# An adaLN block with a mixture of experts: other places for side tasks, the residual on VectorE, and another order in the expert tile

### What does this kernel compute?

```python
mod = (silu(c) @ wmod).reshape(8, 6, 1, 256)
sa, ca, ga, sb, cb, gb = mod[:, 0], ..., mod[:, 5]        # ga, gb kept away from zero
h = layernorm(x) * (1 + ca) + sa                          # x: 8 x 512 x 256
x = x + ga * attention(h)                                 # 16 heads of 16, causal, relative bias
h = layernorm(x) * (1 + cb) + sb
gates = top2(softmax(h @ Wg.T))                           # 8 experts
g = silu(h @ W1' + b1) * (h @ W3' + b3)                   # W' = W plus a product of rank 16
x = x + gb * sum_e gates_e * (g @ W2' + b2)
```

### Which lines change?

In attention, `hT0`, `hT1`, `q` and `k` of the next batch move to earlier steps. The residual, added by GpSimd in one instruction for both halves of `x1` (in the last batch by VectorE), is added by VectorE in halves, each right behind the half's product. Statistics of the second norm go from step 10 to the end of step 9, its application on ScalarE from the end of step 11 to the middle of step 10. VectorE takes `pr0` and `pr1` out of `aux` ahead of the step's last bias. In an expert tile, ScalarE makes `g_hi` of a chunk ahead of the next chunk's SiLU, and the third weight copy and the tile's scale columns (`take_meta`) come at the end; VectorE merges weights first, subtracts `g_lo` ahead of the next chunk's product, and makes the next tile's `x_lo` ahead of the last `g_lo`.

```diff
@@ -79,13 +79,14 @@
 
 STEPS = H
 AUX_PRO = ["hT0", "hT1", "q", "k"]
-AUX_MID = {0: "q1", 1: "k1", 2: "ytr2", 3: "v0", 5: "v1", 6: "ytr3", 7: "yT1", 9: "hT0", 10: "q", 11: "k",
+AUX_MID = {0: "q1", 1: "k1", 2: "ytr2", 3: "v0", 5: "v1", 6: "ytr3", 7: "yT1", 8: "hT1", 9: "q", 10: "k",
            12: "ytr0", 13: "h2T0", 14: "lg", 15: "pos"}
-AUX_END = {6: "yT0", 7: "pr0", 8: "pr1", 9: "hT1", 13: "h2T1", 14: "ytr1"}
+AUX_END = {5: "hT0", 6: "yT0", 7: "pr0", 8: "pr1", 13: "h2T1", 14: "ytr1"}
 POST = ["ytr2", "ytr3", "yT0", "yT1", "pr0", "pr1", "h2T0", "h2T1", "lg", "pos"]
 AHEAD = ["hT0", "hT1", "q", "k"]
 LONG = ["q", "k", "q1", "k1", "v0", "v1", "pr0", "pr1", "lg", "pos"]
-NORM_STEP = 11
+STATS_STEP = 9
+NORM_STEP = 10
 LAG = 2
 
 PV_PARTS = [[0], [1], [2, 3]]
@@ -351,7 +352,7 @@
                                  ).then_inc(last_gb_in, 16)
 
             def keep_x1(p):
-                sp.wait_ge(x1_done, p + 1)
+                sp.wait_ge(x1_done, 2 * (p + 1))
                 sp.dma_start(out[bass.ds(p * T, T), :].rearrange("(t p) c -> p t c", p=P), x1[:]).then_inc(x1_kept, 16)
 
 
@@ -698,6 +699,13 @@
                         copy_transposed(kind, *turned, 1)
                     if kind != "end":
                         exps(kind, b, i, (1,))
+                    if i == NORM_STEP and kind in ("loop", "last"):
+
+                        act.wait_ge(shift_step, 2 * b)
+                        for tt in range(TT):
+                            ins = nc.scalar.activation(rows[:, tt, 0:C], x1[:, tt, :], ACT.Identity, bias=shift[:, tt:tt + 1],
+                                                       scale=rstd[1][:, tt:tt + 1])
+                        ins.then_inc(normed[1], 1)
                     if part and part[2] == len(PV_PARTS) - 1:
                         copy_sums(kind, b, i, *part[:2])
                     for name in reads_of(kind, i, 0):
@@ -712,13 +720,6 @@
                     for name in reads_of(kind, i, 1):
                         if name not in LONG:
                             task(kind, b, name)
-                    if i == NORM_STEP and kind in ("loop", "last"):
-
-                        act.wait_ge(shift_step, 2 * b)
-                        for tt in range(TT):
-                            ins = nc.scalar.activation(rows[:, tt, 0:C], x1[:, tt, :], ACT.Identity, bias=shift[:, tt:tt + 1],
-                                                       scale=rstd[1][:, tt:tt + 1])
-                        ins.then_inc(normed[1], 1)
 
             each_batch(act, body)
 
@@ -818,8 +819,12 @@
                         dve.wait_ge(last_in, 32)
                     else:
                         dve.wait_ge(xr_in, 96 * (bb + 1))
-                    v.tensor_tensor(x1[:, 2 * i:2 * i + 2, :], aux[:, :].rearrange("p (u c) -> p u c", u=2),
+                    half = slice(2 * i, 2 * i + 2)
+                    v.tensor_tensor(x1[:, half, :], aux[:, :].rearrange("p (u c) -> p u c", u=2),
                                     mod_row[:, 0:1, :].to_broadcast([P, 2, C]), ALU.mult).then_inc(aux_free, 1)
+                    dve.wait_ge(aux_free, turn + 1)
+                    v.tensor_tensor(x1[:, half, :], x1[:, half, :], (xin if kind == "end" else h2)[:, half, :], ALU.add
+                                    ).then_inc(x1_done, 1)
                 elif name == "lg":
                     router_choice(bb, turn)
                 elif name == "pos":
@@ -950,22 +955,22 @@
                         add_bias(kind, b, i, (1,))
                     if i == 2 and kind in ("first", "loop"):
                         ln_stats(0, b + 1, xin, x_in, 16 * (b + 1))
-                    if i == 10 and kind != "first":
-                        if kind == "end":
-
-                            dve.wait_ge(aux_free, turn_of(kind, b, "pr1") + 1)
-                            v.tensor_tensor(x1[:], x1[:], xin[:], ALU.add).then_inc(x1_done, 1)
-                        ln_stats(1, b, x1, x1_done, b)
+                    early = [name for name in step_tasks(kind, i - 1, [AUX_END]) if name in LONG]
+                    for name in early:
+                        task(kind, b, name)
+                    if kind != "end":
+                        add_bias(kind, b, i, (2,))
+                    for name in reads_of(kind, i, 0):
+                        if name not in early:
+                            task(kind, b, name)
+                    for name in reads_of(kind, i, 1):
+                        task(kind, b, name)
+                    if i == STATS_STEP and kind != "first":
+                        ln_stats(1, b, x1, x1_done, 2 * b)
                         if kind == "end":
                             dve.wait_ge(rows_free, B)
                             modulate(B)
                             modulate_end(B)
-                    if kind != "end":
-                        add_bias(kind, b, i, (2,))
-                    for name in reads_of(kind, i, 0):
-                        task(kind, b, name)
-                    for name in reads_of(kind, i, 1):
-                        task(kind, b, name)
 
             each_batch(dve, body)
 
@@ -1030,10 +1035,6 @@
                     deviations(1, B)
                     pool.wait_ge(last_gb_in, 16 * TT)
                 else:
-                    pool.wait_ge(aux_free, turn_of(kind, b, "pr1") + 1)
-                    pool.wait_ge(xr_in, 96 * (p + 1))
-                    g.tensor_tensor(x1[:], x1[:], h2, ALU.add).then_inc(x1_done, 1)
-                    pool.wait_ge(x1_done, p + 1)
                     deviations(1, p + 1)
                     pool.wait_ge(rstd_done[1], p + 1)
                     g.tensor_tensor(shift[:], mv[1][:, :, 0], rstd[1][:], ALU.mult).then_inc(shift_step, 1)
@@ -1337,25 +1338,28 @@
                 nc.scalar.copy(goal_f[:], tile_m[:, :, 0:1]).then_inc(meta_taken, 1)
 
             def tile(e, g, splits):
-                for m in range(HK + 1):
-                    if m < HK:
-                        act.wait_ge(h_ready, 4 * g + (m + 1))
-
-                        act.wait_ge(h_read, 4 * g + (m + 1))
-                        nc.scalar.activation(silu[:, m, :], h_bank[m][:, 0:FT], ACT.Silu, bias=b13[:, 0, e, m:m + 1]
-                                             ).then_inc(silu_ready, 1)
-                    else:
-                        take_high(g + 1)
+                def high(m):
+
+                    act.wait_ge(h_read, 4 * g + (m + 5))
+                    nc.scalar.copy(g_hi[:, m, :], h_bank[m][:, 0:FT]).then_inc(g_hi_done, 1)
+
+                for m in range(HK):
                     if m:
-
                         if m == 1:
                             act.wait_ge(y_ready, g + 1)
-                        act.wait_ge(h_read, 4 * g + (m + 4))
-                        nc.scalar.copy(g_hi[:, m - 1, :], h_bank[m - 1][:, 0:FT]).then_inc(g_hi_done, 1)
-                        if m - 1 < len(splits):
-                            split_high(e + 1, splits[m - 1])
-                        if m == 2:
-                            take_meta(e, g)
+                        high(m - 1)
+                    act.wait_ge(h_ready, 4 * g + (m + 1))
+
+                    act.wait_ge(h_read, 4 * g + (m + 1))
+                    nc.scalar.activation(silu[:, m, :], h_bank[m][:, 0:FT], ACT.Silu, bias=b13[:, 0, e, m:m + 1]
+                                         ).then_inc(silu_ready, 1)
+                    if 0 < m < HK - 1 and splits:
+                        split_high(e + 1, splits[m - 1])
+                take_high(g + 1)
+                high(HK - 1)
+                if splits:
+                    split_high(e + 1, splits[-1])
+                take_meta(e, g)
 
             for j in range(6):
                 split_high(0, j)
@@ -1401,17 +1405,18 @@
 
             def tile(e, g, merges):
                 for m in range(HK + 1):
+                    if m < len(merges):
+                        merge(e + 1, merges[m])
+                    if m == HK:
+                        take_low(g + 1)
+                    if m:
+                        dve.wait_ge(g_hi_done, 4 * g + m)
+                        v.tensor_tensor(g_lo[:, m - 1, :], h_bank[m - 1][:, 0:FT], g_hi[:, m - 1, :].bitcast(F32), ALU.subtract
+                                        ).then_inc(g_split, 1)
                     if m < HK:
                         dve.wait_ge(silu_ready, 4 * g + (m + 1))
                         v.scalar_tensor_tensor(out=h_bank[m][:, 0:FT], in0=h_bank[m][:, FT:2 * FT], scalar=b13[:, 1, e, m:m + 1],
                                                in1=silu[:, m, :], op0=ALU.add, op1=ALU.mult).then_inc(h_read, 1)
-                    if m:
-                        dve.wait_ge(g_hi_done, 4 * g + m)
-                        v.tensor_tensor(g_lo[:, m - 1, :], h_bank[m - 1][:, 0:FT], g_hi[:, m - 1, :].bitcast(F32), ALU.subtract
-                                        ).then_inc(g_split, 1)
-                    if m < len(merges):
-                        merge(e + 1, merges[m])
```

(1 more changed line is left out.)

### What did one profiled run look like?

One profiled execution on the slowest core, in us unless ns is written; L12 is line 12 of the kernel. 1 busy time (PEld: TensorE's weight loads), 2 busy tenths in 40 slices (PEclk: granted clock), 3 DMA queues, 4 the chain that ended last, 5 costly groups with the idle time before them and its releaser, 6 DMA issues. The chain is left out here.

```text
span 1076.0 us, 22591 instructions
## 1 busy us (share of the span) xinstructions
PE 917.2 (85%) x6666; PEld 733.2 (68%) x6666; DVE 649.2 (60%) x2108; ACT 602.1 (56%) x1413; POOL 411.8 (38%) x409
## 2 busy tenths in 40 slices
PE   6687897997998997998989975148999999999996
PEld 3264575665665665765756654148999998999996
DVE  3785675765876776776767752244555555556553
ACT  2286676675775785775776750034445545545443
POOL 1043311512413333234123140405657656667545
PEclk9899898998999999998998995569999999999998
DMA  7788746746836846666466511476757747656443
GB/s 226 133 180 211 194 111 108 205 105 123 216 92 148 194 98 179 131 132 182 110 120 172 119 76 59 141 246 176 211 126 179 203 108 202 151 133 150 89 88 51
DMA packets 98049, 158.14 MB, mean 147 GB/s; under 512 B 12916, under 2 KB 58741, under 8 KB 97070
## 3 DMA queue, kind: packets, MB, share of 16 engines
q1 hardware_dynamic: 80862, 124.13, 46.6%
q0 software_dynamic: 17104, 33.10, 13.4%
HBM read 104.23 MB, written 65.76 MB: 158 GB/s over the span
## 5 line engine op out<-in xcount | busy, mean ns | idle before, releaser
L654 ACT ACTIVATE probs<-s_bank,neg_max 128x512 f32<-128x512 f32 (+3 forms) x512 | 254.9, 540 | 106.1 <-DVE neg_max L928 104.9
L928 DVE CUSTOM_DVE_ANT_0 s_bank<-s_bank,bias_w 128x512 f32<-128x512 f32 (+3 forms) x512 | 241.0, 511 | 43.3 <-PE s_bank L489 35.7
L510 PE MATMUL t_bank<-ident,probs 128*128 128x128 f32 x1280 | 213.3, 282 | 14.8 <-DVE probs_t L937 7.3
L489 PE MATMUL s_bank<-k_st,q_st 128*128 128x512 f32 (+3 forms) x512 | 175.2, 386 | 50.9 <-DMA k_st<-qk_d 25.3
L510 PEld LDWEIGHTS t_bank<-ident,probs 128*128 128x128 f32 x1280 | 148.2, 145 | 49.4 <-issue 15.8
L663 ACT COPY probs_t<-t_bank 128x512 f32<-128x512 f32 (+1 forms) x256 | 123.9, 484 | 66.5 <-PE t_bank L510 66.4
L1281 PE MATMUL h_bank<-x_hi,w_hi 128*128 128x256 f32 x560 | 158.4, 283 | 1.5 <-DVE x_lo L1399 1.5
L1281 PE MATMUL h_bank<-x_lo,w_hi 128*128 128x256 f32 x560 | 159.1, 284 | 0.0
L1345 ACT ACTIVATE silu<-h_bank,b 128x256 f32<-128x256 f32 x140 | 66.6, 476 | 165.2 <-PE h_bank L1281 165.2
L1281 PE MATMUL h_bank<-x_hi,w_lo 128*128 128x256 f32 x560 | 158.7, 283 | 0.0
L489 PEld LDWEIGHTS s_bank<-k_st,q_st 128*128 128x128 f32 x512 | 90.1, 196 | 97.0 <-ACT probs L654 55.0
(11 more groups left out here) (186 smaller groups left out, 1545.5 us busy)
## 6 DMA issues: line engine op xcount, KB each, us to landing
q_st<-qk_d SPq DMA_DIRECT2D x128, 128.0 KB, 4.7
k_st<-qk_d SPq DMA_DIRECT2D x128, 128.0 KB, 4.5
rows_d<-pad_d SPq DMA_DIRECT2D x24, 521.0 KB, 6.7
raw<-in_w_all SPq DMA_DIRECT2D x48, 256.0 KB, 3.4
tile_m<-rows_d SPq DMA_DIRECT2D x35, 265.0 KB, 4.0
tile_x<-rows_d SPq DMA_DIRECT2D x36, 256.0 KB, 3.4
qk_d<-part_hi SPq DMA_DIRECT2D x32, 256.0 KB, 3.9
qk_d<-part_lo SPq DMA_DIRECT2D x32, 256.0 KB, 4.7
```

The source lines that it names most:

```text
L489: mm = pe.matmul(s_bank[n % 4][:, col:col + w], q_st[m][:, hl, j * P:(j + 1) * P], k_st[m][:, hl // 2, 0:w], start=True, stop=True)
L510: mm = pe.transpose(t_bank[n % 2][:, col:col + P], probs[h % 4][:, src:src + P], k.ident[:])
L654: nc.scalar.activation(probs[i % 4][:, P_AT[j]:P_AT[j] + w], s_bank[(3 * i + slot) % 4][:, col:col + w], ACT.Exp, bias=neg_max[:, i % 4, j ...
L928: v.tensor_tensor_reduce(s, s, k.bias_w[:, i, T - w:T], -1.0, BIG, ALU.add, ALU.min, neg_max[:, i % 4, j:j + 1]).then_inc(biased, 1)
```

### How long did it take before?

| | before |
|---|---|
| median of three runs | 1075.16 us |
| the profiled execution, its span | 1077.83 us, 1076.0 us |
| busy: PE, DVE, ACT, POOL | 917.2, 649.2, 602.1, 411.8 us |
| 270 to 340 us (one batch of attention, nearly): PE, DVE, ACT, POOL busy | 62.16, 51.51, 52.32, 19.98 of 70 us |
| 800 to 900 us (experts): PE, DVE, ACT, POOL busy | 98.74, 56.75, 50.74, 62.91 of 100 us |
| 1000 to 1060 us (last tiles): PE busy | 60.00 of 60 us |
| granted TensorE clock in these three stretches | 0.99, 1.00, 1.00 of full speed |
| DVE copy of a 128x512 tile out of PSUM (L937), mean | 689 ns |

### Did it help?

New time over old: 0.9947, so faster.

| | before | after |
|---|---|---|
| median of 13 runs each | 1078.24 us | 1071.11 us |
| ratio, 95% interval | | 0.9947, 0.9925 to 0.9968 |
| profiled execution, its span | 1077.83, 1076.0 us | 1069.73, 1067.4 us |
| start of the expert stage in it | 692.75 us | 699.57 us |
| from there to the end of the span | 383.3 us | 367.8 us |

The kernel is faster by half a per cent. The two stages went opposite ways: in the profiled executions attention ended 6.8 us later, and the experts took 15.5 us less. The start of the expert stage is GpSimd's clearing of `low_parts`; this is its row of the timeline after the change (of before: the same row at 692.75).

What follows compares the result with a forecast made beforehand. TensorE was taken to set the time in both stages, so only its waits could be won: attention 10 to 12 us, experts perhaps 2, together about 12 us, giving 1063 us, between 1053 and 1076.

Steps and rivals of the forecast that it cites:

- two terms: Attention, a gain of 10 to 12 us, and experts, perhaps 2 us; together about 12 us.
- The first step: Attention: with q and k about 4.4 us earlier, most of TensorE's 12.7 us wait for the stacked keys' reload should go.
- the wait behind GpSimd's rows: Attention: TensorE's 6.9 us wait, 1.2 a batch, for the second norm's rows; norm's move and GpSimd's lighter work should clear it.
- the wait behind the drains: Attention: TensorE's 3.8 us wait for VectorE to drain the output projection before hT0; it moves rather than goes.
- what goes from TensorE's list is won, less a third: Attention: some 17 to 20 us of waits go over all batches, a good third is given back, leaving 10 to 12 us.
- The premise of a full granted clock: Both stages: TensorE sets the time at a full granted clock, so only its waits can be won.
- the strongest way to a slower time: Attention: norm blocks ScalarE in step 10 and early drains delay biases, 2 to 3 us a batch beyond returns: about 1083 us.
- the matmuls' wait for `g_lo`: Experts: TensorE waits only 4.9 us, for g_lo, so little can be won there.
- a weight copy: Experts: taking a weight copy out of the last chunk's way recovers perhaps 2 us.
- That the last tiles end on GpSimd's additions: Experts: the last tiles end on GpSimd's additions to the output, which the change doesn't shorten.
- The forecast of a slower time: Whole kernel: about 1083 us if attention loses 2 to 3 us a batch more than waits return; slower has chance 0.11.

### Why was the prediction right in direction and wrong in size?

The forecast was 1063 us from 1075, 12 us less; measured were 5.7 us less by the ratio (0.9947) and 7.1 by the medians. It came from two terms, and both were wrong, in opposite directions. The main cause of the measured gain is the new order of the expert tile, which alone took the kernel to 1060.99 us, 0.9844 of before; the attention part brought nothing, 1.0022 when it ran alone (0.9987 to 1.0056), and in the profile of the whole change attention ended 6.8 us later than before.

**Attention, forecast 10 to 12 us less, measured none.** The first step, that q and k one step earlier take away the wait for the reloaded keys, came true: 12.7 us between 130 and 560 us became none. So did the wait behind GpSimd's rows, 6.9 us; the wait behind the drains, forecast to move, fell from 3.8 to 1.1. The step that failed is that what goes from TensorE's list is won, less a third. The list added up to 44.8 us before and 46.1 after. The premise of a full granted clock failed as well: 0.99 was read from one stretch of 70 us, and between 130 and 550 us of the same execution it was 0.96, so the clock was there to be won or lost. What took the place of the waits:

- The norm in step 10, named as the strongest way to a slower time, did hold ScalarE, though not by waiting for its statistics: its own 2.06 us came ahead of the copy of the value sums, for which TensorE waited 2.8 us in every batch, and in five of six batches the granted clock then fell to 0.78 to 0.85 over 10 us, where before it was 1.00. With the norm put back alone the kernel took 1071.16 us against 1079.77 for the attention part, at a clock of 0.944 to 0.954 over whole runs instead of 0.932 to 0.941.
- The statistics at the end of step 9 had no term in the forecast. They put 1.8 us, behind a wait of 1.75 us for q's high part, ahead of step 10's first bias, and ScalarE stood 2.66 us for it. With norm and statistics put back the kernel took 1060.43 us, 16.8 below before. So the early places of q and k, VectorE's residual and its early drains together were worth more than the 10 to 12 us, though not by waits: TensorE's list still held 42.3 us, and most of the gain came with a higher clock (0.949 to 0.954 against 0.929 to 0.942). Which of the three it is wasn't tried, and why the clock held isn't shown.
- At the turn of the loop VectorE stands 3.5 to 4.2 us in both kernels. Scores that waited for the keys had covered it; once the keys were there, TensorE waited 3.1 to 3.4 us for VectorE instead. Putting norm and statistics back left a wait of 2.2 to 2.9 us there.

**Experts, forecast 2 us less, measured 16.** The step that failed is reading what can be won from the matmuls' wait for `g_lo`, 4.9 us, beside a busy share of 98.74%, with perhaps 2 us for a weight copy. A tile with folds took 10.7 to 12.1 us, one without 9.0, and the folds themselves account for 0.9 of that; the rest was stall at the folds and in the last chunk. Overlapping matmul rows read as busy, but the profile before did hold the price elsewhere: TensorE's weight loads waited 16.9 us, 9.6 for `g_lo` and 7.3 for VectorE's merge at the folds, and 1.3 after. ScalarE's own list held another sign, 7.6 us for the load of the scale columns, which stood between two chunks; 4.0 of the 14.1 us that the last six pairs of such tiles gained are this wait. ScalarE's order alone brought 10.9 us: it took away the waits for the scale columns and for `g_lo` and left those at the folds. VectorE's alone cost 8.5 us, 4.8 of them in the experts: it took away the folds' waits and lengthened those for `g_lo`. Together they won 15.5 us in the experts. That the last tiles end on GpSimd's additions was true of the chain before, and held nothing up: the end moved with the tiles.

That the time still fell into the range, 1053 to 1076, is luck: attention came out 10 to 19 us worse than forecast (alone, and in the profile of the whole change) and the experts some 14 us better. The forecast of a slower time doesn't follow from its own terms either: 2 to 3 us a batch more than the waits return make 14 to 21 us over seven batches, not the 8 that lie between 1075 and 1083.

The two runs of single parts do not multiply to the whole (0.9866 against 0.9947, and their intervals allow up to 0.995); the profiles put the difference into attention, at a lower granted clock, and why is open.

### What carries over to other kernels?

Where matmul rows overlap, price a stall by the waits of the weight loads (16.9 us here, beside 4.9 for the matmuls), by the period of a tile against one without the extra work, and by distances from start to start; and read the waits of the engines that feed TensorE. A sum of waits that stays the same doesn't mean the same time: look at the granted clock beside it, over the whole stage. An early place for one engine's side task is a late place for whatever stands behind it in that engine's order: here 2 us of norm and 1.8 us of statistics, each moved up by a step, cancelled what the moves had won. Orders on two engines that hand work to and fro are one change; half of it may be slower than neither.

### What did the runs show of the hardware?

VectorE stood 3.5 to 4.2 us between the last instruction of one pass of the loop over batches and the first of the next, in every profile here, with nothing in the profile that it waited for once its input was early ([4.19 <-issue]). The Trainium skill, "Runtime: NRT & Kernel Launch", section "Instruction fetch mechanics", says that a taken branch to a target outside the fetched window makes the engine fetch that code first. The row is in keeping with that, but no run here changed the loop, so the cause is not shown.

The clock was lower behind the norm's stall of 2.77 us. A stretch of 10 us around it after the change (start and end, busy us of PE, PEld, DVE, ACT and POOL with instructions, granted clock, DMA share, GB/s):

```profile
160.00:170.00 10.00, 7.23 (x44) 4.80 (x45) 6.14 (x24) 8.21 (x19) 5.13 (x6) 0.83 0.99 205
```

and with the norm put back in the attention part:

```profile
160.00:170.00 10.00, 7.30 (x52) 4.41 (x52) 8.23 (x30) 8.83 (x20) 1.74 (x4) 1.00 0.96 198
```

Behind the stall the clock was granted at 0.83 in this stretch, that is at the lower of its two levels (1.2 of 2.4 GHz) for some of the time; with the stall cut to 0.8 us it stayed at 1.00. It didn't follow every time: the same stall at 320 us left 1.00, and so did, with the norm put back, a stall of 3.04 us at 495 us. So the length of one stall alone doesn't decide it in these runs.
